# A fused attention, state-space and mixture-of-experts layer: the work ahead of the first sequence shared out anew among GpSimd, ScalarE and VectorE

## The diff under test

- GpSimd's set-up (`wdrive`, `wv`, the bias rows in three bf16 parts) waits for the third group of normalised tiles. The bias rows are packed side by side over the partitions, so that each operation has 128 elements a partition instead of 512; a selector `sel` with four forms replaces `sel0`.
- Of the normalisation, VectorE writes the tiles of sequences 0 to 2 and ScalarE those of sequence 3. Of the router's transposed inputs, ScalarE writes three (each into a buffer of its own) and VectorE the last. ScalarE's `xn` of sequences 0 and 1 goes behind the gate of sequence 0.
- The ranks' matmuls (`beside(0)` on PE) go behind the gate product of sequence 0.
- The product of `inblk` and `valf` goes from GpSimd to VectorE, ahead of the `inpos` compares.
- For sequence 0, all 16 `kx` copies and `vx` (four operations) are ScalarE's; VectorE transposes `vT` ahead of its read of the ranks.
- GpSimd starts two gathers ahead of the splits of sequence 0, the other four behind them.

```diff
@@ -62,8 +62,8 @@
-R_G, R_O, R_M2, R_OB = 0, D, 2 * D, 3 * D
-R_N = 4 * D
+R_G, R_O, R_M2 = range(3)
+R_N = 2 * D
 QR = 32
@@ -129,8 +129,8 @@
         vec = sb("vec", [P, V_N])
-        rowp = sb("rowp", [RP, R_N], BF16)
-        sel0 = sb("sel0", [RP, P], BF16)
+        rowp = sb("rowp", [RP, D], BF16)
+        sel = sb("sel", [RP, 4, P], BF16)
         wqkv = sb("wqkv", [P, 3 * D])
@@ -206,8 +206,9 @@
-        xrT = mix[:, 0:2, :]
-        rowf = mix[0:RP, 2, 0:R_N]
+        xrT = [mix[:, 0, :], mix[:, 1, :], x2[:, :], xy[:, :]]
+        rowf = mix[0:RP, 2, 0:D]
+        rowg = mix[0:RP, 2, D:R_N]
         ET = E * T
@@ -216,7 +217,7 @@
         slotf = early[:, 9 * ET:11 * ET].rearrange("p (k e t) -> p k e t", k=K, e=E)
-        logitq = vT[:, :]
+        logitq = yS[:, :]
         tcmp = early[0:1, 13 * ET:13 * ET + NT * E].rearrange("p (t e) -> p t e", e=E)
@@ -365,7 +368,7 @@
                 sp.dma_start(dst, src).then_inc(w_in, 16)
-            for dst, src in ((wqkv[:, :], wqkv_d), (wug[:, :], wug_d), (bw[:, :], bw_d), (rowf, row_d)):
+            for dst, src in ((wqkv[:, :], wqkv_d), (wug[:, :], wug_d), (bw[:, :], bw_d), (mix[0:RP, 2, 0:R_N], row_d)):
                 sp.dma_start(dst, src).then_inc(wm_in, 16)
@@ -373,7 +376,10 @@
             for b in range(NB):
-                sp.wait_ge(xh_ready, b + 1)
+                if b < NB - 1:
+                    sp.wait_ge(xh_ready, b + 1)
+                else:
+                    sp.wait_ge(xh_act, 1)
                 for k in range(K):
@@ -420,20 +426,19 @@
             pool.wait_ge(w_in, 64)
+            pool.tensor_copy(sel[:, :, :], const[0:RP, C_SEL:C_SEL + 4].unsqueeze(2).to_broadcast([RP, 4, P])
+                             ).then_inc(pool_setup, 1)
             pool.tensor_copy(iota[:, :], const[:, C_IO:C_IO + P]).then_inc(pool_const, 1)
...
+            pool.wait_ge(xh_ready, NB - 1)
             pool.wait_ge(wm_in, 64)
...
                              ).then_inc(pool_setup, 1)
-            pool.tensor_tensor(sel0[:, :], ones[0:RP, :], const[0:RP, C_SEL:C_SEL + 1].to_broadcast([RP, P]),
-                               ALU.mult).then_inc(pool_setup, 1)
-
-            pool.tensor_tensor(rowf[:, R_M2:R_M2 + D], rowf[:, R_M2:R_M2 + D], rowf[:, R_OB:R_OB + D], ALU.add
-                               ).then_inc(pool_setup, 1)
+            pool.tensor_tensor(rowf, rowf, rowg, ALU.add).then_inc(pool_setup, 1)
             pool.wait_ge(pool_setup, 4)
@@ -471,7 +476,7 @@
                 pool.wait_ge(act_y, b + 2)
-                pool.wait_ge(norm1, 3)
+                pool.wait_ge(norm1, 2)
                 need(pool, rstd_ready, b)
@@ -484,6 +489,10 @@
                     add_y(b)
+                else:
+                    for t in range(2, RING):
+                        gather(t)
+                    pool.wait_ge(oid_ready, 1)
                 for n in range(4, 6):
@@ -513,23 +522,19 @@
                 if n == 0:
-                    pool.wait_ge(inblk_ready, 1)
-                    pool.tensor_tensor(inblk[:, :, :], inblk[:, :, :], valf[:, :].unsqueeze(2).to_broadcast(
-                        [P, K * T, NT]), ALU.mult).then_inc(pool_val, 1)
                     for b in range(NB):
...
                     pool.wait_ge(gid_ready, 1)
-                    for t in range(RING):
+                    for t in range(2):
                         gather(t)
-                    pool.wait_ge(oid_ready, 1)
...
                 pool.wait_ge(var3_ready, h + 1)
-                pool.tensor_tensor(rstd3[:, own], ln3[:, h, 3, :], power[:, :], ALU.pow).then_inc(rstd3_ready, 1)
+                pool.tensor_tensor(rstd3[:, own], ln3[:, h, 3, :], power[:, 0:T // 2], ALU.pow).then_inc(rstd3_ready, 1)
                 pool.wait_ge(rstd3_ready, h + 1)
@@ -543,8 +548,12 @@
+            last = NB - 1
             act.wait_ge(nmr_ready, 1)
-            norm(range(T // 4))
+            for t in range(last * TB, T):
+                ins = act.activation(xhat[:, t, :], x[:, t, :], ACT.Identity, scale=lnt[:, 7, t:t + 1],
+                                     bias=lnt[:, 8, t:t + 1])
+            ins.then_inc(xh_act, 1)
             act.wait_ge(w_in, 64)
@@ -552,21 +561,23 @@
-            for b in range(NB):
+            for b in range(last):
+                if b == last - 1:
+                    first_norm(0)
+                    first_norm(1)
                 act.wait_ge(pe_xT, b + 1)
-                if b >= 2:
-                    act.wait_ge(pe_logit, b - 1)
-                act.activation(xrT[:, b % 2, :], XT4[b][:, :], ACT.Identity,
+                act.activation(xrT[b], XT4[b][:, :], ACT.Identity,
                                scale=vec[:, V_RW:V_RW + 1], bias=vec[:, V_RB:V_RB + 1]).then_inc(act_xT, 1)
-                if b == 0:
-                    first_norm(0)
-            for b in range(1, NB):
+            act.wait_ge(dve_xT, 1)
+            for b in range(2, NB):
                 first_norm(b)
-            norm(range(T // 4, T // 2))
...
+                if n == 3:
+                    act.wait_ge(nmr_ready, 2)
+                    norm(range(T // 2))
                 if n == 4:
@@ -598,6 +609,13 @@
                                          scale=const[:, C_HEAD + 4 * g + m:C_HEAD + 4 * g + m + 1])
+                    if b == 0 and i == 7:
+                        act.wait_ge(dve_vT, 1)
+                        blocks = vx[:, :, :].rearrange("p k (g m d) -> p (k g) m d", g=HG, m=4)
+                        for n in range(4):
+                            made = act.activation(blocks[:, :, n, :], vT[:, :].rearrange("p (n d) -> p n d", d=DH),
+                                                  ACT.Identity, scale=const[:, C_BLK + n * DH:C_BLK + n * DH + 1])
+                        made.then_inc(act_vx, 1)
                     if i == len(mine) - 3:
@@ -693,17 +711,23 @@
             def turn(b):
-                pe.wait_ge(xh_ready, b + 1)
+                if b < NB - 1:
+                    pe.wait_ge(xh_ready, b + 1)
+                else:
+                    pe.wait_ge(xh_act, 1)
                 for t in range(TB):
...
             def route(b):
-                pe.wait_ge(act_xT, b + 1)
+                if b < NB - 1:
+                    pe.wait_ge(act_xT, b + 1)
+                else:
+                    pe.wait_ge(dve_xT, 1)
                 for q in range(4):
                     last = mm(GC[q * W:(q + 1) * W, b * P:(b + 1) * P], rw[:, :],
-                              xrT[:, b % 2, :].rearrange("p (t q j) -> p t q j", q=4, j=W)[:, :, q, :],
+                              xrT[b].rearrange("p (t q j) -> p t q j", q=4, j=W)[:, :, q, :],
                               start=True, stop=True)
@@ -724,7 +748,7 @@
                         if i == 0:
-                            pe.wait_ge(pool_val, 1)
+                            pe.wait_ge(val_ready, 1)
                         if i % T == 0:
@@ -734,12 +758,11 @@
             pe.sem_inc(pe_pv, 1)
-            pe.wait_ge(pool_setup, 3)
             pe.wait_ge(act_xn, 1)
-            pe.wait_ge(logit_read, 1)
-
-            def bias_row(out, at):
-                mm(out, sel0[:, :], rowp[:, at:at + D].unsqueeze(1).to_broadcast([RP, TB, D]),
+            pe.wait_ge(wm_in, 64)
+
+            def bias_row(out, r):
+                mm(out, sel[:, r, :], rowp[:, :].unsqueeze(1).to_broadcast([RP, TB, D]),
                    start=True, stop=False, skip_group_check=True)
@@ -772,7 +795,11 @@
                 mm(GB[:, :], wqkv[:, D:2 * D], xa[:, :], start=True, stop=True).then_inc(pe_k, 1)
-                beside(0)
+                if b:
+                    beside(0)
+                if b == 0:
+                    pe.wait_ge(logit_read, 1)
+                pe.wait_ge(pool_setup, 3)
                 mm(GC[:, :], wdrive[:, :], xa[:, :], start=True, stop=True).then_inc(pe_drive, 1)
@@ -781,7 +808,7 @@
                 per_tile(GB, xa, wug[:, D:2 * D]).then_inc(pe_gate, 1)
-                for n in range(1, 4):
+                for n in range(0 if b == 0 else 1, 4):
                     beside(n)
@@ -804,7 +831,8 @@
                         pe.wait_ge(dve_scan, b + 2)
-                        pe.wait_ge(dve_vx, b + 1)
+                        pe.wait_ge(act_vx, 1)
+                        need(pe, dve_vx, b)
                         for t in range(TB):
@@ -932,7 +960,7 @@
             v.sem_inc(dve_pT, 2)
-            v.sem_inc(dve_kx, 1)
+            v.sem_inc(dve_kx, 2)
             v.sem_inc(dve_scan, 1)
@@ -960,20 +988,22 @@
                 link(stt(y, w, 1.5, y, ALU.add, ALU.mult))
-            tt(lnt[:, 7, :], lnt[:, 5, :], lnt[:, 6, :], ALU.mult).then_inc(dve, 1)
-            count[0] += 1
-
-            stt(lnt[:, 10, :], lnt[:, 0, :], -1.0, lnt[:, 5, :], ALU.mult, ALU.mult).then_inc(nmr_ready, 1)
-            v.wait_ge(dve, count[0])
-
-            for b in range(NB):
+            link(tt(lnt[:, 7, :], lnt[:, 5, :], lnt[:, 6, :], ALU.mult))
```

(54 more changed lines are left out.)

## The computation

```python
xn = _layernorm(x)
x = x + attn_ref(xn, ...) + ffn_ref(xn, ...)

# attn_ref
xn = _layernorm(x, ln1_g, ln1_b)
attn = _windowed_attn(xn, W_qkv, W_O, b_O)        # 16 heads, window 32
ug = xn @ W_ug + b_ug
u = ug[..., :S_DIM]
g = jax.nn.sigmoid(ug[..., S_DIM:])
drive = xn @ B_w + u
states = scan(s = A * s + drive)
x = x + g * attn + (1.0 - g) * (states @ C_w)
h = _layernorm(x, ln2_g, ln2_b)
x = x + gelu(h @ mlp_W1 + mlp_b1) @ mlp_W2 + mlp_b2

# ffn_ref
xhat = _ln_stats(x)
router_logits = (xhat * router_ln_w + router_ln_b) @ router_w + router_b
routing_weights, selected = top_k(router_logits, 2)
routing_weights = softmax(routing_weights)
eo[e] = gelu((xhat * exp_ln_w[e] + exp_ln_b[e]) @ w1[e] + b1[e]) @ w2[e] + b2[e]
combined = sum over the two of routing_weights * eo[selected]
out = _ln_stats(combined) * out_ln_w + out_ln_b
```

## Where the time went without the edit

| what | us |
|---|---|
| median of 3 runs | 276.56 (275.65 to 277.4) |
| the profiled execution, its own time | 276.14 |
| span in its trace | 274.3 |
| busy: PE, DVE, ACT, POOL | 202.6, 185.4, 147.2, 150.0 |
| first transpose of a normalised tile on PE begins (L698) | 17.75 |
| DVE reads the logits (transpose, L978) | 24.11 |
| DVE reads the ranks (L997) | 30.68 |
| DVE begins the `kx` copies of sequence 0 (L1074) | 45.24 |
| softmax of sequence 0 begins on DVE (L1098) | 51.78 |
| last split of sequence 0 on POOL ends | 67.90 |
| first expert tile transposed on PE (L883) | 70.99 |
| gathers and scatters of POOL alone make the chain of waits | 88.21 to 115.86 |

### Profiler output for the unedited kernel

One profiled execution on the slowest core, in us unless ns is written; L12 is line 12 of the kernel. 1 busy time (PEld: TensorE's weight loads), 2 busy tenths in 40 slices (PEclk: granted clock), 3 DMA queues, 4 the chain that ended last, 5 costly groups with the idle time before them and its releaser, 6 DMA issues.

```text
span 274.3 us, 6024 instructions
## 1 busy us (share of the span) xinstructions
PE 202.6 (74%) x2151; PEld 151.3 (55%) x2151; DVE 185.4 (68%) x514; ACT 147.2 (54%) x365; POOL 150.0 (55%) x143
## 2 busy tenths in 40 slices
PE   0046702796799998776999997969999987679820
PEld 0023301253699968444799884548897954346520
DVE  3994899988356247988632079978322669969954
ACT  1048560116667879324565786245747962384661
POOL 1440053877458778888465777785643335841230
PEclk9998865598599999998999999989999999979995
DMA  6727001950048987600456878003578014600023
GB/s 199 206 84 223 0 0 52 323 206 5 26 117 279 361 285 220 221 2 0 124 173 170 286 223 269 35 2 115 144 186 277 22 31 131 188 2 1 0 63 90
DMA packets 23023, 36.65 MB, mean 134 GB/s; under 512 B 2833, under 2 KB 16402, under 8 KB 22994
## 3 DMA queue, kind: packets, MB, share of 16 engines
q1 hardware_dynamic: 20498, 31.15, 36.5%
q0 software_dynamic: 2496, 5.12, 6.6%
HBM read 30.56 MB, written 5.70 MB: 132 GB/s over the span
## 4 chain that ended last, share of the span: by engine, by line
PE 38%; DVE 37%; POOL 10%; issue 7%; ACT 3%; DMA 2%; POOLq 0%; SPq 0%; ACTq 0%; DVEq 0%
PE S L891 10%; PE EO L902 10%; POOL expert_rows L504 4%; DVE smax L1105 4%; DVE sc L1110 4%; POOL xg L497 4%; DVE S L1103 3%; DVE pS L1116 3%; PE OV L874 3%; DVE pT L1030 2%; POOL pT L465 2%; PE S L801 2%; DMA x<-in_x 2%; DVE comb L1194 2%; PE XT L883 1%
## 5 line engine op out<-in xcount | busy, mean ns | idle before, releaser
L504 POOL DMA_INDIRECT expert_rows<-eo,oid x39 | 43.8, 1122 | 34.4 <-DVE eo L1181 28.3
L497 POOL DMA_INDIRECT xg<-token_rows,gid x39 | 41.3, 1058 | 22.0 <-PE XT L883 10.0
L657 ACT ACTIVATE heT<-S,pk 128x128 f32<-128x128 f32 x156 | 44.6, 374 | 10.8 <-PE S L891 10.3
L465 POOL TENSOR_TENSOR pT<-pS,const 128x512 f32<-128x512 f32 x32 | 40.5, 1276 | 10.9 <-DVE pS L1116 10.8
L1181 DVE TENSOR_TENSOR eo<-EO,pk 128x128 f32<-128x128 f32 x39 | 11.3, 291 | 50.7 <-PE EO L902 46.1
L801 PE MATMUL S<-kx,qT 128*32 128x256 f32 x512 | 36.0, 410 | 11.9 <-DVE sc L1110 6.7
L891 PE MATMUL S<-xeT,pk 128*128 128x128 f32 x312 | 44.6, 289 | 0.0
L902 PE MATMUL EO<-pk,heT 128*128 128x128 f32 x312 | 42.9, 282 | 0.7 <-DVE eo L1181 0.7
L613 ACT ACTIVATE pr<-sc 128x256 f32<-128x256 f32 x32 | 13.4, 418 | 54.9 <-DVE sc L1110 54.9
L891 PEld LDWEIGHTS S<-xeT,pk 128*128 128x128 f32 x312 | 41.1, 205 | 1.6 <-issue 1.4
L902 PEld LDWEIGHTS EO<-pk,heT 128*128 128x128 f32 x312 | 39.5, 198 | 1.1 <-ACT heT L657 0.6
(11 more groups left out here) (185 smaller groups left out, 347.9 us busy)
## 6 DMA issues: line engine op xcount, KB each, us to landing
pk<-in_pk SPq DMA_DIRECT2D x39, 579.0 KB, 5.0
token_rows<-xhat SPq DMA_DIRECT2D x8, 256.0 KB, 3.6
pk<-expert_rows SPq DMA_DIRECT2D x8, 256.0 KB, 5.0
x<-in_x SPq DMA_DIRECT2D x4, 256.0 KB, 3.9
xg<-token_rows,gid POOLq DMA_INDIRECT x39, 4.9
expert_rows<-eo,oid POOLq DMA_INDIRECT x39, 4.4
m<-in_m SPq DMA_DIRECT2D x2, 256.0 KB, 3.9
out<-comb SPq DMA_DIRECT2D x1, 512.0 KB, 3.2
```

Of the source, the lines that this page charges most:

```text
L465: pool.tensor_tensor(pT[:, k, :, :, :].rearrange("p a g s q -> p (a g) s q"), pS[:, k, :, :].rearrange("p a g q -> p (a g) q").unsqueeze(2 ...
L497: pool.indirect_dma_start(xg[:, u, :], None, xh_d, bass.IndirectOffsetOnAxis(ap=gid[:, t:t + 1], axis=0)).then_inc(row_in[u], 16)
L504: pool.indirect_dma_start(es_d, bass.IndirectOffsetOnAxis(ap=oid[:, t:t + 1], axis=0), eo[:, u, :], None).then_inc(row_out[u], 16)
L657: ins = act.activation(heT[:, u, c * P:(c + 1) * P], S[u][:, c * P:(c + 1) * P], ACT.Gelu, bias=pk[:, b1 + c:b1 + c + 1])
```

## Expected

VectorE's chain of waits was taken to bound the head until 52 us. Terms 4.3 - 1.1 + 0.8 + 5.5 = 9.5 us, less 0.5 us for gathers, gave 9.0 us net: 267.6 us, range 264.5 to 271.5 us.

## On the chip

New time over old: 0.9583, so faster.

The changed kernel takes 265.14 us (median of 4 runs, 264.64 to 266.36) against 276.90 us of the kernel before on the same chip (also 4 runs). The ratio is 0.9583, 95% interval 0.9539 to 0.9627: faster by 4.2%.

A forecast was written before the change was run, and what follows sets the result against it.

The forecast's parts named there:

- GpSimd slows VectorE beside it: Head, normalisation: engines contend; with set-up behind, Newton step about 0.2 us, first transposes near 13.7 instead of 17.75 us.
- The logits 4.3 us earlier: Head, up to the routing logits: with set-up moved behind and norms shared, logits should come 4.3 us earlier.
- 1.1 us charged because the rank matmuls stand behind the q, k, v and gate products: Head, TensorE: rank matmuls wait behind the q, k, v and gate products, a cost of 1.1 us.
- 0.8 us from the one-hot stretch: Head, one-hot tables: product and compares one after the other on VectorE, about 1.4 + 4.3 us, gain 0.8 us.
- 5.5 us from the copies of sequence 0: Head, before the softmax: kx copies (2.5 us) and vx with its transpose (3.0 us) leave VectorE's chain, gain 5.5 us.
- 0.5 us charged for the four gathers: GpSimd, behind the splits: four late gathers, some 5 us, mostly fit into slack; cost 0.5 us.
- The gain reaches the end: After the head: nothing depends on absolute time, so the net 9.0 us should reach the kernel's end.

## Afterwards

### Why the prediction came out as it did

The main cause of the 11.5 us is that the copies of sequence 0 left VectorE, on which the whole head waits: with 6 `kx` copies and `vx` given back to it, all else kept, the kernel takes 271.44 us instead of 265.14 us (ratios 0.9850 and 0.9583 to the kernel before, 7.4 us, uncertainty about 1.4). The second cause is GpSimd's set-up: moving it behind the normalisation in the kernel before, and nothing else, brings 276.14 to 272.67 us (ratio 0.9864, 3.8 us). The first was taken out of the changed kernel and the second put into the kernel before, so the two need not add up; by the ratios they make 11.2 us. At the last exponential of sequence 0, where the traces can be compared best, they are 6.1 and 3.0 us of the 9.4 us gained. Moving `inblk`'s product and the rank matmuls was not run alone.

The prediction was 267.6 us, a gain of 9.0 us, with a range of 264.5 to 271.5 us. Measured were 265.14 us, 0.6 us above the lower end. Point by point:

- **GpSimd slows VectorE beside it: with its set-up moved behind, Newton steps of 0.2 us and the first transpose 4.05 us earlier, at 13.7 us.** Right in kind. The last Newton step fell from 1.04 to 0.20 us, and the first transpose came at 14.11 us, 3.64 us earlier, of which 0.22 us is an earlier arrival of `x`. In the changed kernel one collision is left, at the moment when the constants land. VectorE, then POOL:

```profile
8.75 0.60 DVE L979 TENSOR_SCALAR lnt<-lnt 128x16 f32<-128x16 f32 x1
```

```profile
8.71 0.61 POOL L429 CAST sel<-const 96x512 bf16<-96x512 f32 x1 [7.17 <-DMA rb<-in_rb]
```

  VectorE's step of 16 elements a partition took 0.60 us, where its neighbours take 0.17, and ended 0.03 us after GpSimd's cast. It looks as if it stood still while the other ran. The Trainium skill, page "SBUF — State Buffer", section "Who interferes with whom", says that the two engines share a pair of ports, which VectorE needs in its 2-port modes or with two inputs from SBUF, and that whichever issues first holds the pair for its whole instruction while the other blocks. The trace agrees with the blocking; which mode this step ran in it does not show. The collision is not there in every execution: with six gathers first, where the program is the same up to here, the same step began 0.05 us ahead of the cast and took 0.17 us, and the first transpose came at 5.89 instead of 6.26 us after the statistics.
- **The logits 4.3 us earlier, the last 0.25 us of it through shared norms.** Too high: 3.2 us from the span's start, 3.0 us from the end of the statistics. Half of what is missing lies ahead of the first transpose, half behind it: the stretch from there to the logits did not shrink but went from 6.36 to 6.78 us. With all norms on VectorE and ScalarE's table load kept early it took 6.61 us, and the logits came 0.28 us earlier still. This step failed: the sharing had no value. In the changed kernel the chain of waits runs through TensorE's transposes and router products from 14.11 to 19.39 us.
- **1.1 us charged because the rank matmuls stand behind the q, k, v and gate products.** Not due. The q and k products took 2.04 and 1.78 us before; in the changed kernel they follow the routing at once and take 1.10 and 1.02 us, at the full granted clock (1.00 in the stretch from 22 to 28 us, 0.72 from 24 to 30 us before). The rank matmuls waited for VectorE, after the gate product was done. TensorE before, then changed:

```profile
25.50 2.04 PE L773 MATMUL GA<-xa,wqkv 128*128 128x512 f32 x2 [1.56 <-ACT xn1T L551]
```

```profile
20.97 1.10 PE L796 MATMUL GA<-xa,wqkv 128*128 128x512 f32 x2 [0.15 <-issue]
...
27.12 0.49 PE L746 MATMUL XT<-gT,const 128*128 128x128 f32 x2 [1.36 <-DVE gT L1023]
```

  The stretch from logits to ranks still grew by 0.4 us, because VectorE began its row maxima 1.59 us after the logits instead of 1.19 us. It took 6.97 us in all four traces with shared norms and 6.57 us, as before, in both without, with the rank matmuls in their new place. In those two, VectorE pauses for 0.46 us ahead of its read of the logits instead, in both cases without a wait that the profile shows. Where this pause comes from is open; the place of the rank matmuls cost nothing.
- **0.8 us from the one-hot stretch, with GpSimd's product done by VectorE ahead of its compares.** Measured 0.49 us from the ranks to `gid`. Small, right in sign.
- **5.5 us from the copies of sequence 0, with ScalarE ready near 42 us.** Right as far as it went: 5.34 us up to the softmax's start, and ScalarE was ready at 40.5 us. The transpose of `vT`, which stays on VectorE, fell into the time in which it had waited for the ranks (0.71 us before). Missing was what follows: the softmax took 12.23 instead of 13.22 us. TensorE no longer pauses ahead of the scores, and its granted clock in the 12.5 us up to the last exponential was 0.99 (0.85 before). With the copies back on VectorE the pause and the lower clock (0.83) came back, and the softmax took 13.76 us.
- **0.5 us charged for the four gathers that GpSimd now starts behind the splits.** Not due: from the last exponential to the last addition both traces take 205.9 us. The decisive point was one that I treated as a detail. With all six gathers ahead of the splits the kernel takes 268.96 us (ratio 0.9760, 4.9 us more), and TensorE waits 3.60 us for the first split.
- **The gain reaches the end.** Right in these two traces: 9.42 us at the last exponential of sequence 0, 9.47 us at the last addition.

The sum held by luck as well, because errors cancelled. Against the 9.0 us forecast, 1.3 us at the logits and 0.5 us at the one-hot tables and the copies were missing; 0.7 us too much charged for the ranks, 0.5 us for the gathers and 1.0 us of faster softmax came on top. That makes 9.4 us, and the traces show 9.47 us from the end of the statistics and 9.8 us in span. The rest up to the 11.5 us is not explained by an edit: the profiled execution of the changed kernel was the slowest of its four, and where two executions can differ is shown in the last section.

### What to carry to other kernels

When one engine carries the head alone, take from it what another can finish before it is needed, and look at once at what the earlier start meets next: here six gathers of 1.25 us on GpSimd would have taken back 4.9 of 7.4 us. Keep long GpSimd work away from short, chained VectorE steps; one wait for a semaphore was worth 3.8 us, and of the wide form's cost in its new place only 0.56 us was left for narrower operations to save. An edit that removes ScalarE's first activation also moves its table load, so see where the load stands before reading an experiment.

### What the runs showed of the hardware

- **The clock after a pause differs between executions of like work.** Behind the softmax TensorE gets little work while ScalarE loads a table and writes `xn`. In the changed kernel the next 6 us had a granted clock of 0.61 and the 8 us after them 0.65. With the set-up beside the Newton steps, where this part of the program is the same, they had 1.00 and 0.79. Windows of the changed kernel, then of the other:

```profile
55.36:61.36 6.00, 2.89 (x66) 1.79 (x66) 4.50 (x5) 5.81 (x13) 4.92 (x6) 0.61 0.06 16
61.36:69.36 8.00, 8.00 (x47) 7.92 (x48) 2.33 (x5) 3.59 (x12) 5.59 (x7) 0.65 0.22 54
```

```profile
55.41:61.41 6.00, 2.05 (x66) 1.21 (x66) 4.61 (x6) 5.81 (x13) 4.92 (x6) 1.00 0.06 16
61.41:69.41 8.00, 8.00 (x56) 7.96 (x57) 3.23 (x6) 4.63 (x16) 6.17 (x7) 0.79 0.32 98
```

  In those 8 us TensorE was busy throughout in both, but did 47 matmul instructions in one and 56 in the other. From the last exponential to the first split of sequence 1 the two took 50.83 and 49.63 us, 1.2 us apart. The kernel before took 50.86 us there. Over the eight traces the time from the last exponential of sequence 0 to VectorE's last addition ran from 203.2 us (copies back) to 205.9 us (before and changed). That this is also why the times differ by 11.5 us and the traces by 9.8 us is an inference, since the other executions left no trace.
- **The place of ScalarE's first table load depends on what stands ahead of its first activation.** In the changed kernel the load ran at 0.72 us, 12 us ahead of the first activation, which waits for VectorE. Without shared norms it ran at 15.05 us, behind a wait for TensorE and right ahead of the first activation. What decides between the two was not taken apart. The load took 1.28 us and cost 1.98 us of the logits' time when it fell behind the first transposes (14.74 against 12.76 us). The Trainium skill, page "ScalarE: Activation LUTs", section "What ACT_TABLE_LOAD costs", gives about 1283 ns for the load itself; the trace agrees with 1.28 us. Why the logits lost 0.7 us more than the load itself is open.
